# Five of thirteen neighbour slots of the first graph by 0/1 products on TensorE, and the adjacency ahead of the features

**Profiler page.** One profiled execution on the slowest core, in us unless ns is written; L12 is line 12 of the kernel. 1 busy time (PEld: TensorE's weight loads), 2 busy tenths in 40 slices (PEclk: granted clock), 3 DMA queues, 4 the chain that ended last, 5 costly groups with the idle time before them and its releaser, 6 DMA issues.

```text
span 1801.0 us, 34718 instructions
## 1 busy us (share of the span) xinstructions
PE 1371.1 (76%) x13403; PEld 1020.8 (57%) x13403; DVE 1369.8 (76%) x4083; ACT 1191.1 (66%) x1609; POOL 1016.5 (56%) x962
## 2 busy tenths in 40 slices
PE   1001488798979898798969888788879897889975
PEld 0000366477556666576547666566657665667654
DVE  5622388898879887898879887988879875983486
ACT  2200357795669847885779846985779656984595
POOL 2777757676576657567575557566676657300000
PEclk9999699898999899898999899898989899989988
DMA  4625232613261134213251235214251124000000
GB/s 161 167 51 52 51 96 57 109 38 92 48 124 35 41 96 86 72 39 97 50 121 37 43 92 105 55 33 107 46 108 33 45 49 52 22 13 1 1 1 12
DMA packets 73885, 114.31 MB, mean 63 GB/s; under 512 B 16723, under 2 KB 50646, under 8 KB 73686
## 3 DMA queue, kind: packets, MB, share of 16 engines
q0 software_dynamic: 29696, 60.88, 19.9%
q1 hardware_dynamic: 43990, 50.95, 8.7%
HBM read 103.37 MB, written 8.39 MB: 62 GB/s over the span
## 4 chain that ended last, share of the span: by engine, by line
PE 39%; DVE 29%; ACT 19%; issue 7%; POOL 5%; DMA 0%; SPq 0%; POOLq 0%; ACTq 0%; DVEq 0%; another core or an unknown queue 0%
ACT pos L610 6%; PE ps_a L1021 5%; DVE pos L1344 5%; PE ps_m L982 5%; PE ps_e L955 4%; POOL gathered L435 4%; PE ps_e L857 4%; ACT vp_sb L596 4%; DVE best_in L1128 3%; PE ps_a L911 3%; DVE gathered L1231 3%; PE ps_m L1009 3%; PE ps_a L974 3%; ACT h L537 3%; DVE v_sb L1422 2%
## 5 line engine op out<-in xcount | busy, mean ns | idle before, releaser
L435 POOL DMA_INDIRECT gathered<-feature_table,idx x832 | 889.1, 1069 | 448.2 <-issue 253.7
L610 ACT ACTIVATE pos<-ps_e,big_dst 128x1024 bf16<-128x1024 f32 x552 | 565.0, 1209 | 25.8 <-DVE pos L1352 13.2
L1344 DVE TENSOR_TENSOR pos<-pos,mask_t 128x1024 bf16<-128x1024 bf16 x512 | 325.6, 687 | 10.0 <-ACT pos L610 9.8
L1021 PEld LDWEIGHTS ps_a<-vp_sb,pos 128*128 128x128 bf16 x4096 | 210.8, 103 | 32.0 <-DVE pos L1344 18.4
L1021 PE MATMUL ps_a<-vp_sb,pos 128*128 128x102 bf16 x4096 | 225.8, 218 | 0.0
L429 POOL TENSOR_TENSOR all_out<-all_out,recip 128x1024 f32<-128x1024 f32 x8 | 15.4, 1928 | 302.0 <-DVE recip L1441 302.0
L1231 DVE TENSOR_TENSOR gathered<-gathered 128x128 f32<-128x128 f32 (+2 forms) x256 | 128.6, 523 | 60.1 <-DMA gathered<-feature_table,idx 55.6
L857 PE MATMUL ps_e<-h_t,src_bc 128*128 128x512 f32 x288 | 139.8, 608 | 0.0
L955 PE MATMUL ps_e<-v_sb 128*128 128x512 f32 x256 | 132.1, 598 | 9.6 <-ACT v_sb L667 9.6
L1390 DVE CUSTOM_DVE_ANT_0 pos<-ps_e,pos 128x1024 f32<-128x1024 f32 x64 | 78.1, 1220 | 76.7 <-ACT pos L678 73.6
L982 PE MATMUL ps_m<-pos 128*128 128x128 f32 x1024 | 128.1, 280 | 8.5 <-DVE xres L1405 8.5
(11 more groups left out here) (192 smaller groups left out, 2512.5 us busy)
## 6 DMA issues: line engine op xcount, KB each, us to landing
adj_sb<-in_adj SPq DMA_DIRECT2D x32, 1024.0 KB, 16.9
gathered<-feature_table,idx POOLq DMA_INDIRECT x832
xin<-in_x SPq DMA_DIRECT2D x8, 512.0 KB, 8.7
x<-in_x SPq DMA_DIRECT2D x8, 512.0 KB, 4.1
feature_table<-h SPq DMA_DIRECT2D x8, 512.0 KB, 5.7
out_x<-xres SPq DMA_DIRECT2D x8, 512.0 KB
over_rows<-feature_table,over_idx POOLq DMA_INDIRECT x96, 5.4
w_sb<-in_w SPq DMA_DIRECT2D x1, 128.0 KB
```

The source lines that it names most:

```text
L435: pool.indirect_dma_start(out=out, out_offset=None, in_=tables[parity], in_offset=bass.IndirectOffsetOnAxis(ap=index, axis=0)).then_inc(do ...
L610: act.activation(pos[:, head % 2, j, :], wide_e[head % 2 if g else 1], ACT.Relu, bias=big_dst[:, j, head:head + 1], scale=STEEP).then_inc( ...
L1021: last = pe.matmul(tiles_a[:, t, 0:6 * W], pos[:, head % 2, j, rows(t)], vp[1][:, j, head, :, :].rearrange("p k w -> p (k w)"), start=Fals ...
L1344: dve.tensor_tensor(here, here, mask_t[:, j, :], ALU.min).then_inc(pos_ready, 1)
```

**Starting point.**

- median of 3 runs: 1802.78 us (1801.9 to 1803.38)
- profiled execution: 1802.9 us, span 1801.0 us
- busy share of the span: PE, DVE, ACT, POOL: 76%, 76%, 66%, 56%
- mean granted TensorE clock: 0.935
- 0 to 160 us: busy PE, DVE, POOL: 7.4, 69.1, 96.6 us
- 80 to 160 us: busy PE: 1.09 us
- granted clock, 160 to 180, 180 to 200, 200 to 220 us: 0.87, 0.50, 0.78

**Computes.**

```python
def _L0_gnn_ref(A, X, W, b):
    S = 25
    mask = A != 0
    pri = -jnp.arange(N)
    scores = jnp.where(mask, pri, neg_inf)
    vals, idx = jax.lax.top_k(scores, S)          # the first 25 neighbours of each node
    feats = where(valid, X[idx], neg_inf)
    agg = feats.max(axis=2)
    agg = where(degree <= S, maximum(agg, 0.0), agg)
    return relu(concatenate([X, agg], -1) @ W + b)
...
h = maximum(_layernorm(x), 0.0)
x = x + _L0_gnn_ref(adj, h, ...)                  # gather and maximum
x = x + _L1_gnn_ref(relu(_layernorm(x)), adj, ...)  # attention, one head, masked by adj
x = x + _L2_gnn_ref(relu(_layernorm(x)), adj, ...)  # dense attention
x = x + _L3_gnn_ref(relu(_layernorm(x)), adj, ...)  # attention, eight heads
```

**Modification.** For the first graph GpSimd gathers 8 slots of each tile (EARLY) in place of 13. The other five (DENSE) are found on TensorE: the mask, turned ahead of the first attention, is multiplied with triangular and full matrices of ones, which counts for each node and neighbour how many neighbours come earlier; VectorE compares that number with a slot's, which gives a 0/1 matrix, and TensorE multiplies it with the features, split into three bf16 parts. VectorE keeps the maximum of the five products and joins it to the gathered one after that has been turned. All four pieces of the first adjacency are requested at the start, the first ahead of the features, into a second buffer; VectorE begins the search ahead of the layer norm's sums. The first attention finds its mask turned already, and some products without use (keep_warm) are put between the steps from the last gather to the projection. Declarations of semaphores and the moves of a few setup products to another bank are left out.

```diff
 OVER = SLOTS - FEW
+EARLY = 8
+DENSE = FEW - EARLY
 MISS = 1024.0
...
         b0_parts = sb("b0_parts", [1, 3, C], BF16)
-        ones_b = sb("ones_b", [1, P], BF16)
+        ones_b = sb("ones_b", [P, P], BF16)
+        before_b = sb("before_b", [P, P], BF16)
+        ident_miss = sb("ident_miss", [P, P], BF16)
         w1_sb = sb("w1_sb", [P, C])
...
         hp = pos_f[:, 7 * N:8 * N].rearrange("p (t c) -> p t c", t=T)
+        first_adj = pos[:, 0, :, :].rearrange("p t n -> p (t n)").bitcast(I32).rearrange("p (t n) -> p t n", t=HALF)
+        place_key = pos[:, 0, :, :].rearrange("p t n -> p (t n)").bitcast(F16).rearrange("p (t n) -> p t n", t=T)
+        picked = pos[:, 1, :, :]
+        h0_rest = v_sb[:, 0:T * C].rearrange("p (t c) -> p t c", t=T)
+        h0_parts = vp_sb[:, 0:3 * T * C].rearrange("p (k t c) -> p k t c", k=3, t=T)
+        dense_max = h_t
         q_t = v_sb[:, 0:N]
...
         turn_banks = [(ps_n[:, :], ps_n[:, :]), (ps_a[:, 0, :], ps_a[:, 1, :]), (ps_a[:, 0, :], ps_a[:, 1, :])]
+        count_banks = [wide_a, wide_e[1]]
+        dense_banks = [wide_e[0], wide_a]
         FIRST_BANKS, NEXT_BANKS = (ps_n[:, :], ps_m[:, :]), (ps_e[:, 2, :], ps_e[:, 3, :])
...
                 at = 2 * (q % 2)
-                sp.dma_start(adj_sb[:, at:at + 2, :], adj_d[nb, :, 2 * q:2 * q + 2, :])\
+                rows = first_adj if nb == 0 and q >= 2 else adj_sb
+                sp.dma_start(rows[:, at:at + 2, :], adj_d[nb, :, 2 * q:2 * q + 2, :])\
                     .then_inc(adj_loaded[q], 16)
...
+            load_adj(0, 0)
             load_x(0)
-            load_adj_half(0, 0, True)
+            for q in (1, 2, 3):
+                load_adj(0, q)
             for dst, src in loads:
...
             load_x_next(1)
-            load_adj_half(0, 1)
             load_adj_half(1, 0)
...
                     pool.sem_inc(gathers_begun, 1)
-                    for s in range(FEW):
+                    for s in range(FEW if nb else EARLY):
                         gather(gathered[:, t % RING, s * C:(s + 1) * C], parity, idx[:, parity, t, s:s + 1],
...
                     act.wait_ge(adj_loaded[t // 2], nb * 16 + 16)
-                act.activation(far[:, parity, t, :], adj_sb[:, t % HALF, :], ACT.Relu, bias=far_sb[:, 0:1], scale=-FAR)\
+                rows = first_adj if nb == 0 and t >= HALF else adj_sb
+                act.activation(far[:, parity, t, :], rows[:, t % HALF, :], ACT.Relu, bias=far_sb[:, 0:1], scale=-FAR)\
                     .then_inc(far_ready, 1)
...
                 own = Own()
-                for j in (0, 1):
+                for j in (0, 1) if b else ():
                     turn_mask(b, j)
                 exps(b, 0)
-                for j in (2, 3):
+                for j in (2, 3) if b else ():
                     turn_mask(b, j)
                 split(b, 0, 0, 0)
-                for j in (4, 5):
+                for j in (4, 5) if b else ():
                     turn_mask(b, j)
                 split(b, 0, 0, 1)
-                for j in (6, 7):
+                for j in (6, 7) if b else ():
                     turn_mask(b, j)
...
             own = Own()
+            def copy_key(j):
+                act.wait_ge(place_counted, j + 1)
+                act.activation(place_key[:, j, :], count_banks[j % 2], ACT.Copy).then_inc(place_key_ready, 1)
+            def split_features(k):
+                if k:
+                    act.wait_ge(h0_rest_ready, 1)
+                act.activation(h0_parts[:, k, :, :], h0_rest if k else h0[:, :, :], ACT.Copy)\
+                    .then_inc(h0_part_ready, 1)
             act.wait_ge(consts, 14)
-            act.wait_ge(weights_in, N_WEIGHTS)
+            for t in range(HALF):
+                far_row(0, 0, t)
             for f in range(2):
                 next_deviation(0, f)
+            for f in range(2):
                 next_norm(0, f, True)
-            for t in range(HALF):
-                far_row(0, 0, t)
-            next_turn_features(0, FIRST_BANKS)
             for t in range(HALF, T):
                 far_row(0, 0, t)
+            act.wait_ge(weights_in, N_WEIGHTS)
+            next_turn_features(0, FIRST_BANKS)
+            act.wait_ge(h0_ready, T)
+            split_features(0)
+            turn_mask(0, 0)
+            for j in range(1, T):
+                turn_mask(0, j)
+                copy_key(j - 1)
+                if j == HALF:
+                    split_features(1)
+            copy_key(T - 1)
             for f in range(2):
...
                 next_norm(1, f, False)
-            turn_chosen(0)
             for t in range(HALF):
                 far_row(1, 1, t)
+            turn_chosen(0)
             for f in range(2):
...
                 for k in range(3):
...
+            def count_places(j):
+                if j >= 2:
+                    pe.wait_ge(place_key_ready, j - 1)
+                pe.wait_ge(mask_t_ready, j + 1)
+                for f in range(2):
+                    o, c = count_banks[j % 2][:, f * 512:f * 512 + 512], slice(f * 512, f * 512 + 512)
+                    pe.matmul(o, before_b[:, :], mask_t[:, j, c], start=True, stop=False)
+                    for i in range(j):
+                        pe.matmul(o, ones_b[:, :], mask_t[:, i, c], start=False, stop=False)
+                    last = pe.matmul(o, ident_miss[:, :], mask_t[:, j, c], start=False, stop=True)
+                last.then_inc(place_counted, 1)
+            def dense(s):
+                if s >= 2:
+                    pe.wait_ge(dense_max_ready, s - 1)
+                for j in range(T):
+                    pe.wait_ge(picked_ready, s * T + j + 1)
+                    for k in range(3):
+                        for f in range(2):
+                            c = slice(f * 512, f * 512 + 512)
+                            last = pe.matmul(dense_banks[s % 2][:, c], h0_parts[:, k, j, :], picked[:, j, c],
+                                             start=(j == 0 and k == 0), stop=(j == T - 1 and k == 2))
+                    last.then_inc(picked_used if j < T - 1 else dense_done, 1)
             def attention(b, parity, has_next, has_far):
-                for j in (0, 1):
+                for j in (0, 1) if b else ():
                     turn_mask(b, parity, j)
...
                 spread_max(b, 0)
-                for j in range(2, T):
+                for j in range(2, T) if b else ():
                     turn_mask(b, parity, j)
...
             pe.transpose(ps_e[:, 2, 0:C], ww_sb[:, :], ident[:, :]).then_inc(setup_pe, 1)
+            next_turn_features(0, FIRST_BANKS)
+            turn_mask(0, 0, 0)
+            turn_mask(0, 0, 1)
+            count_places(0)
+            turn_mask(0, 0, 2)
             pe.wait_ge(setup_v, 9)
...
+            for j in range(1, T):
+                count_places(j)
+                if j + 2 < T:
+                    turn_mask(0, 0, j + 2)
             pe.wait_ge(setup_v, 17)
-            pe.wait_ge(h0_t_ready, 2)
             rank(0)
-            list_chosen(0)
-            turn_chosen(0)
+            pe.wait_ge(mask_t_ready, T)
+            pe.wait_ge(h0_parts_done, 1)
+            for s in range(DENSE):
+                dense(s)
+                if s == 0:
+                    list_chosen(0)
+                if s == 1:
+                    turn_chosen(0)
             pe.wait_ge(chosen_t_ready, 1)
+            pe.wait_ge(dense_max_ready, DENSE)
             for f in range(2):
-                if f == 0:
-                    pe.wait_ge(h0_t_ready, 2)
+                keep_warm(8 if f == 0 else 40, ps_e[:, 3, :])
                 next_turn(0, f)
+                keep_warm(2, ps_e[:, 3, :])
                 spread_over(0, f)
+                keep_warm(2, ps_e[:, 3, :])
                 next_linear(0, f)
+            keep_warm(6, ps_e[:, 3, :])
             pe.wait_ge(x1_ready, 2)
-            for f in range(2):
-                turn(0, 0, f)
+            turn(0, 0, 0)
+            keep_warm(10, ps_e[:, 3, :])
+            turn(0, 0, 1)
+            keep_warm(2, ps_e[:, 3, :])
             project(0, 0)
...
+                if nb == 0:
+                    for n in (4, 2):
+                        fold(rows[:, 0:n * C], rows[:, 0:n * C], rows[:, n * C:2 * n * C]).then_inc(v_next, own.one())
+                        dve.wait_ge(v_next, own.value)
+                    fold(agg[:, t, :], rows[:, 0:C], rows[:, C:2 * C]).then_inc(agg_ready, 1)
+                    return
                 for n in (6, 3):
...
             nxt0 = Own()
-            for f in range(2):
-                next_moments(0, f, nxt0)
-                next_shift(0, f)
-            parts0 = iter(SEARCH_PARTS)
-            for _ in range(HALF + 3):
-                search(0, 0, nxt0, *next(parts0))
-            dve.wait_ge(weights_in, N_WEIGHTS)
             sv = setup_v
             dve.tensor_copy(identb[:, :], ident[:, :]).then_inc(sv, 1)
+            dve.tensor_scalar(ident_miss[:, :], ident[:, :], -MISS, None, ALU.mult)
```

(134 more changed lines are left out.)

**Outcome.** Change in run time: -3.4%.

| | before | after |
|---|---|---|
| median | 1802.81 us (1801.9 to 1803.38, 4 runs) | 1740.74 us (1740.27 to 1741.4, 4 runs) |
| profiled span | 1801.0 us | 1738.5 us |
| ratio | | 0.9656, 95% interval 0.9641 to 0.9671 |

The account below looks back on a forecast made before the run. The prediction took GpSimd's indirect DMAs to bound the first 213 us. Its terms, -50 (DMAs) - 5 (earlier start) + 5 (picking against gathers) + 13 (tail) - 3 (mask) = -40 us, gave 1763 us, between 1743 and 1785.

Parts of the forecast that it names:

- GpSimd bounds the opening, and 40 DMAs are worth 50 us: First 213 us: GpSimd's indirect DMAs, about 1.25 us apart, set the time; removing 40 of 116 saves 50 us.
- The earlier start is worth 5 us: Start of the first graph: with the whole adjacency early, the search and GpSimd's start come some 5 us sooner.
- Picking ends near 130 us, level with the gathers, and costs 5 us: First graph: five passes of row products on TensorE, from near 60 us, end near 130 us like the gathers; 5 us added.
- The tail grows by 13 us for the extra fold and the warming products, and the mask returns 3: Last gathers to first attention: extra fold and 70 warming products (16 us, part hidden) add 13 us; mask takes off 3.
- The mask returns 2 to 4 us: First attention: the mask no longer turned there saves 2 to 4 us, entered in the sum as 3 us.
- The way to the other side, TensorE at 1.2 GHz in the rounds: First graph's picking: at 1.2 GHz each of five rounds takes 22 us, kernel at 1810 us; chance of slower 0.04.

**Why the forecast was too small.**

The main cause of the 62.1 us is the length of GpSimd's queue. Before, 116 indirect DMAs followed each other at 152.3 / 116 = 1.31 us each, the last one's landing included, and the second half of the linear step waited for the last. With 76 the same stretch took 103.8 us: 48.5 us less. The earlier adjacency and search alone, with all 116 gathers, took 1793.19 us against 1803.41 us before; the rest of the change, from 1793.19 to 1740.74 us, is the 40 gathers and a shorter way from the last of them to the first attention. That picking the five slots on TensorE cost nothing on the path is shown by doing each of its products twice: picking then ended 53.4 us later, but the kernel became only 42.4 us longer. Of the 11 us between, 7.8 us are time that picking had had to spare, and some 3 us come from later steps that ran at the higher clock. (Picking means the 240 products that take the rows of the five slots; crowded nodes are those with more than 13 neighbours.)

The forecast missed by 22 us: 16 us in the steps behind the gathers, 5 us in the picking and 4 us in the earlier start, less 3 us that came out worse than forecast (1.5 us in GpSimd's queue, 1.7 us behind the start of the first attention).

Point by point:

- **GpSimd bounds the opening, and 40 DMAs are worth 50 us.** Right: 48.5 us. The pace of 1.25 us is that of most DMAs; the means that the forecast gave, 990 ns and 0.30 us, add up to 1.29 us, so to 52 us. The remaining 76 ran somewhat slower, at 1045 ns and not 993 ns each for those of the slots, which cost some 3 us.
- **The earlier start is worth 5 us.** Right in kind, too small: the first gather came at 28.06 us, not at 37.41 us, and alone this was worth 10.2 us in the medians. The 5 us had no row behind them. The forecast had moved the adjacency but not reckoned that the search also goes ahead of the layer norm's sums and of the weights: VectorE's search began at 7.13 us in place of 19.21 us, when ScalarE had first waited 11.15 us for the weights.
- **Picking ends near 130 us, level with the gathers, and costs 5 us.** Wrong: it cost nothing. It began at 52.9 us, since VectorE's search was done by then, and its five rounds took 10.5 us each where 12 to 15 us had been forecast: TensorE set their pace (52.3 us of products in 52.7 us), while VectorE's comparisons followed each other every 0.36 us and not 0.69; it was close behind, busy for 18.6 of the 20 us from 80 to 100 us. Picking ended at 105.6 us, and after 4.4 us of steps behind it TensorE waited 7.8 us for the crowded nodes' rows. With every product done twice the kernel took 1783.15 us, 42.4 us more; so picking was hidden, with 7.8 us to spare.
- **The tail grows by 13 us for the extra fold and the warming products, and the mask returns 3.** This is the step that failed, and the largest error. The tail from the last tile's fold to the first attention shrank by 5.9 us: 10 us of growth had been forecast, a miss of 16 us. The warming products (74, not the 70 reckoned with) were priced by TensorE's time for them, 16 us, with only a small part of it hidden. They stand where TensorE waits for gathers or for another engine: the 40 in front of the second half ended 1.2 us after the last fold, and that is nearly all they cost. The extra fold, 0.69 us, ran beside TensorE's spreading product. And the warming products changed the clock of what follows: with them it read 1.00 from 134.5 to 150 us, without them 0.62 from 134.5 to 155 us. Without them the kernel took 1745.16 us, 4.4 us more, and the tail 22.6 us in place of 17.9: the four transposes took 1.13 us in place of 0.45, the projection 2.97 us in place of 1.61. That tail of 22.6 us is 1.1 us shorter than the one before, 0.95 us of it because the fold of eight slots took 1.47 us and that of thirteen 2.42 us.
- **The mask returns 2 to 4 us.** Its second half is nothing: from the first exponentials of the first attention to its first product it took 11.98 us before (215.93 to 227.91 us) and 11.97 us after (152.32 to 164.29 us). Ahead of the maximum TensorE's 0.89 us of turns left the path, but 0.67 us in which TensorE waits for VectorE's copy and maximum, which the turns had hidden, took their place: 0.2 us came back.
- **The way to the other side, TensorE at 1.2 GHz in the rounds.** It did not come: in the windows from 40 to 100 us TensorE was busy for 18.6 to 19.9 of each 20 us and the granted clock read 1.00. It fell behind the idle 7.8 us: 0.63 from 110 to 118 us and 0.52 from 118 to 126 us, while the steps of the first half ran. What rounds of twice the length are worth is seen where the products were doubled: 42 us, so the change would still have been faster, 1783 us against 1803. There the steps behind the rounds ran at the higher clock; a kernel with both the rounds and these steps at the lower one was not run.

The sum by stretches: -9.4 for the start, -48.5 for the queue, -5.9 for the tail, +1.7 lost behind it, 1.6 of this in the first graph's attention layers (not followed to its cause), together -62.1 us. The forecast had -5, -50 with +5, and +10.

The Trainium skill, TensorE: Matmul & The Clock Gate, section "Loop structure matters more than you think", has matmuls that follow a long wait run cold, which is its word for the lower level. The trace agrees: the products of the linear step are 0.43 us apart behind the wait of 7.8 us, and 0.22 us apart behind the 40 warming products.

What is not settled is why the gathers of the slots took 1045 ns and not 993 ns. The kernel with the early adjacency alone had 987 ns, so it comes with the counting and picking. Each of the nine stretches of VectorE's comparisons overlaps a gather of 1.08 us or more, where most take 0.94 us (the longest 2.01 us at 72.96 us, beside four comparisons from 73.44 us), but no run took the comparisons away. They can't be the whole account: the kernel before has none, and its gather at 90.55 us, beside a fold, took 1.71 us. The Trainium skill, SBUF — State Buffer, in the warning on DVE and DMA in the section "SBUF: two separate sides", says that GpSimd cannot write descriptors while VectorE runs in one of its 2-port modes. That would fit the comparisons, and it was not tried.

**What to carry to other kernels.**

Where one engine's queue is the path and another engine idles beside it, count what the queue loses, and then ask when the replacement can begin and which wait ends last; here 53 us of picking on TensorE, for the 48 us taken from GpSimd, cost nothing on the path, with 7.8 us to spare. Products without use are not to be priced by their own time: look at what TensorE waits for where they stand, and at the granted clock of the steps behind them. After the change the balance is near: with four of the eight remaining gathers of each tile left out only 10 us came back, since picking then sets the end, so the next step would have to shorten picking and the tail as well.

**What was not expected of the hardware.**

The granted clock of a window can mislead. From 20 to 40 us the row of the changed kernel reads 1.00, yet the first counting products, at 26.98 to 28.87 us, stand some 0.43 us apart, and those from 30.8 us on 0.22 us apart; here the spacing of like products tells the level and the row doesn't. The chain of waits has the first four (start us, us, what):

```profile
26.98 0.61 PE ps_a L951
27.59 0.43 PE ps_a L954
28.02 0.43 PE ps_a L951
28.44 0.43 PE ps_a L954
```

And 512-column bf16 products in a stream, 240 of them with a weight load each, took 0.22 us each at the higher level (52.7 us in all), so that their weight loads of 98 ns were hidden.
